# A ring of five state buffers instead of four, and three buffers of low weight parts instead of four

### Which function is being tuned?

```python
x = jnp.einsum('ed,bld->bel', in_proj_w, hidden_states)
...
delta = softplus(einsum('er,brl->bel', dt_proj_w, dt_lo) + dt_proj_b)
A = -jnp.exp(A_log)
def step(state, xs):
    d_t, B_t, C_t, u_t = xs
    dA = jnp.exp(d_t[..., None] * A)
    state = state * dA + (d_t * u_t)[..., None] * B_t[:, None, :]
    y_t = jnp.einsum('ben,bn->be', state, C_t)
    return (state, y_t)
...
y = (y + D * u) * silu(z)
...
x = x + mixer(ctx_1024, layernorm(x))
n = layernorm(x)
x = x + einsum('bsh,dh->bsd', silu(n @ w_gate.T) * (n @ w_up.T), w_down)
```

### Which lines change?

The ring `st` has five buffers instead of four; as 16 is no multiple of 5, the buffer of a state is counted through all units, not from each unit's start, and the wait ahead of the input product is worked out for the state that stood five places before. `wlow` has three buffers instead of four, counted through all tiles in the same way; the loads before the first tile are three instead of four, and each later load is issued three tiles before its use instead of four. Both kinds of buffer are of one size, so the memory used is the same.

```diff
-SBUFS = 4
+SBUFS = 5
 STORE_JP = 4
-LOWS = 4
+LOWS = 3
...
+        def ring(u, n):
+
+            return st[(NST * u + n) % SBUFS]
...
-                        if jp < LOWS // 2:
-                            for tile in range(2 * jp, 2 * jp + 2):
+                        if jp < 2:
+                            for tile in range(2 * jp, min(2 * jp + 2, LOWS)):
                                 sp.wait_ge(low_stored[tile], 16)
                                 sp.dma_start(wlow[tile][:].bitcast(F32), low_parts[tile]).then_inc(wlow_loaded[tile], 16)
...
-                pe.wait_ge(wlow_loaded[tile % LOWS], 16 * (HT // LOWS * v + tile // LOWS + 1))
+                low = (HT * v + tile) % LOWS
+                pe.wait_ge(wlow_loaded[low], 16 * ((HT * v + tile) // LOWS + 1))
...
-                    act.dma_start(wlow[tile % LOWS][:].bitcast(F32), low_parts[(tile + LOWS) % HT]
-                                  ).then_inc(wlow_loaded[tile % LOWS], 16)
+                    act.dma_start(wlow[g % LOWS][:].bitcast(F32), low_parts[(tile + LOWS) % HT]
+                                  ).then_inc(wlow_loaded[g % LOWS], 16)
...
-                if NST * u + n < NST + SBUFS:
-                    wait(dve, tallied, NST * u + n - SBUFS + 1)
-                elif n % 2 == 0:
-                    wait(dve, paired, PAIRS * (u - 1) + n // 2 - 1)
-                elif n == 3:
-                    wait(dve, added, u - 1)
+                w, m = divmod(NST * u + n - SBUFS, NST)
+                if w < 1:
+                    wait(dve, tallied, NST * w + m + 1)
+                elif m % 2 == 0:
+                    dve.wait_ge(paired, PAIRS * (w - 1) + m // 2 + 1)
+                elif m == NST - 1:
+                    dve.wait_ge(added, w)
                 else:
-                    wait(dve, summed, 16 * ((PAIRS - 1) * (u - 1) + ((n - 3) // 2 if n > 3 else 0)))
-                nc.vector.tensor_tensor(st[n % SBUFS][:], ps_du[:],
+                    dve.wait_ge(summed, 16 * ((PAIRS - 1) * (w - 1) + m // 2 + 1))
+                nc.vector.tensor_tensor(ring(u, n)[:], ps_du[:],
                                         brow[n // 2 % 2][:, n % 2:n % 2 + 1, :].broadcast_to([P, ET, L]),
                                         ALU.mult).then_inc(input_ready, 1)
```

More of the change, by code:

```diff
@@ L511, in tally @@
                     mm = nc.tensor.matmul(ps[TILE_BANK[i]][:], ident[:],
-                                          st[n % SBUFS][:, 2 * i:2 * i + 2, :].rearrange("p e t -> p (e t)"),
+                                          ring(0, n)[:, 2 * i:2 * i + 2, :].rearrange("p e t -> p (e t)"),
                                           start=False, stop=(n == NST - 1))
@@ L562, in feed @@
                         products = ((whigh[:, tile, cols], xhigh), (whigh[:, tile, cols], xlow),
-                                    (wlow[tile % LOWS][:, cols], xhigh))
+                                    (wlow[low][:, cols], xhigh))
                         for m, (weights, data) in enumerate(products):
@@ L944, in scale @@
                 pool.wait_ge(scanned, 2 * (NST * u + n + 1))
-                s = st[n % SBUFS]
+                s = ring(u, n)
                 if h == 0:
@@ L954, in pair @@
                 pool.wait_ge(scaled, NST * u + 2 * jp + 2)
-                s = st[(2 * jp + 1) % SBUFS]
-                nc.gpsimd.tensor_tensor(s[:], s[:], st[2 * jp % SBUFS][:], ALU.add).then_inc(paired, 1)
+                s = ring(u, 2 * jp + 1)
+                nc.gpsimd.tensor_tensor(s[:], s[:], ring(u, 2 * jp)[:], ALU.add).then_inc(paired, 1)
             def add(u, h, jp):
```

### What does the profiler show before the change?

How to read it: one execution, slowest core, us unless ns; L and a number is a source line. 1 busy time by engine, 2 the same in 40 slices (tenths; PEclk the granted TensorE clock), 3 DMA queues, 4 the chain that set the end, 5 groups by cost and what they waited for, 6 DMA issues and landing times.

```text
span 834.7 us, 11569 instructions
## 1 busy us (share of the span) xinstructions
PE 731.2 (88%) x4036; PEld 538.9 (65%) x4036; DVE 677.2 (81%) x1015; ACT 448.8 (54%) x959; POOL 624.8 (75%) x445
## 2 busy tenths in 40 slices
PE   3286665999899989998899899999999799999997
PEld 2132244778568855886488747875787578858883
DVE  3799999999998999999998899999989976732221
ACT  5768846873477546763677356745774544302010
POOL 3689968888899997888999888899999875660000
PEclk8596987999999999999999999999999999999999
DMA  8557649988658954997488657876697665723410
GB/s 318 170 178 262 235 169 325 289 244 293 170 127 256 279 173 106 254 273 240 119 225 249 222 139 198 231 276 173 173 251 230 177 187 170 237 75 129 149 52 25
DMA packets 61466, 167.93 MB, mean 201 GB/s; under 512 B 6992, under 2 KB 9424, under 8 KB 61408
## 3 DMA queue, kind: packets, MB, share of 16 engines
q1 hardware_dynamic: 36496, 76.48, 27.6%
q10 hardware_dynamic: 17856, 65.02, 22.9%
q0 software_dynamic: 7056, 25.69, 16.4%
HBM read 126.53 MB, written 14.94 MB: 169 GB/s over the span
## 4 chain that ended last, share of the span: by engine, by line
PE 34%; DVE 24%; POOL 22%; ACT 9%; issue 6%; DMA 4%; SPq 0%; ACTq 0%; POOLq 0%; DVEq 0%
PE ps L565 17%; PE ps L545 12%; POOL st L949 10%; DVE st L1153 9%; DVE st L1134 5%; POOL st L956 5%; DVE st L1148 3%; ACT ps_da L775 3%; DMA acc<-st 2%; POOL acc L967 1%; POOL gate L987 1%; DMA ahead_x<-gu 1%; POOL acc L970 1%; PE ps L483 1%; DVE gu L1193 1%
## 5 line engine op out<-in xcount | busy, mean ns | idle before, releaser
L949 POOL TENSOR_TENSOR st<-st,crow 128x1024 f32<-128x1024 f32 x128 | 313.3, 2457 | 42.7 <-DVE st L1153 37.6
L565 PE MATMUL ps<-xhigh,whigh 128*128 128x256 f32 x1024 | 310.7, 303 | 10.2 <-DVE gu L1199 6.3
L775 ACT ACTIVATE ps_da<-delta,decay 128x255 f32<-128x255 f32 (+1 forms) x512 | 220.4, 469 | 148.6 <-DVE st L1153 87.8
L565 PE MATMUL ps<-xhigh,wlow 128*128 128x256 f32 x1024 | 287.9, 281 | 0.0
L565 PE MATMUL ps<-xlow,whigh 128*128 128x256 f32 x1024 | 287.9, 281 | 0.0
L545 PE MATMUL ps<-wd,gu 128*128 128x512 f32 x512 | 239.4, 603 | 12.1 <-DVE gu L1199 7.6
L565 PEld LDWEIGHTS ps<-xhigh,whigh 128*128 128x128 f32 x1024 | 193.9, 189 | 33.8 <-DVE gu L1199 17.6
L565 PEld LDWEIGHTS ps<-xlow,whigh 128*128 128x128 f32 x1024 | 194.0, 189 | 11.1 <-issue 11.0
L565 PEld LDWEIGHTS ps<-xhigh,wlow 128*128 128x128 f32 x1024 | 193.7, 189 | 0.0
L1153 DVE TENSOR_TENSOR_SCAN st<-ps_da,carry,st 128x256 f32<-128x256 f32 x256 | 174.8, 733 | 0.9
L545 PEld LDWEIGHTS ps<-wd,gu 128*128 128x128 f32 x512 | 91.8, 192 | 110.0 <-issue 95.2
(11 more groups left out here) (96 smaller groups left out, 606.1 us busy)
## 6 DMA issues: line engine op xcount, KB each, us to landing
wlow<-low_parts ACTq DMA_DIRECT2D x124, 512.0 KB, 4.9
acc<-st POOLq DMA_DIRECT2D x49, 512.0 KB, 7.9
brow<-bc_rows SPq DMA_DIRECT2D x64, 256.0 KB, 6.2
crow<-bc_rows SPq DMA_DIRECT2D x64, 256.0 KB, 3.8
xch<-in_x SPq DMA_DIRECT2D x4, 1024.0 KB, 8.6
wd<-in_w_gu SPq DMA_DIRECT2D x8, 512.0 KB, 8.4
low_parts<-wd SPq DMA_DIRECT2D x8, 512.0 KB, 5.4
x<-in_x SPq DMA_DIRECT2D x8, 512.0 KB, 7.3
```

The costliest lines, as they stand in the source:

```text
L565: mm = nc.tensor.matmul(bank[:, i * L:(i + 1) * L], weights, data[:, k, :], start=(k == 0 and m == 0), stop=(k == DT - 1 and m == 2))
L775: a = nc.scalar.activation(ps_da[i][:, e, 1 - h:], delta[h][:, et, 1 - h:], ACT.Exp, scale=decay[:, et, n:n + 1])
L949: nc.gpsimd.tensor_tensor(s[:], s[:], crow[n // 2 % 2][:, n % 2:n % 2 + 1, :].broadcast_to([P, ET, L]), ALU.mult).then_inc(scaled, 1)
```

### How fast was the old version?

| | before |
|---|---|
| time, median of 3 | 838.5 us (838.45 to 838.97) |
| profiled execution | 836.71 us, span 834.7 us |
| mean granted clock of TensorE | 0.955 |
| busy: PE matmul | 731.2 us (88%) |
| busy: DVE (VectorE) | 677.2 us (81%) |
| busy: POOL (GpSimd) | 624.8 us (75%) |
| busy: ACT (ScalarE) | 448.8 us (54%) |
| chain that ended last | PE 34%, DVE 24%, POOL 22%, ACT 9%, issue 6%, DMA 4% |

### What did the forecast say?

TensorE, VectorE and GpSimd share the limit, each busy 79 to 81 of 86 us. A gain of 1 to 2.5 us against 0.5 to 1 us added makes about 1 us less: 837.4 us, range 833.8 to 841.0.

### Faster or slower?

New time over old: 1.0084, so slower.

The changed kernel takes 844.7 us (median of 5, 842.87 to 851.43) against 838.5 us, a ratio of 1.0084 with a 95% interval from 1.0056 to 1.0112: slower. The profiled execution took 843.95 us, its span is 841.8 us.

A forecast was written before the change was run, and what follows sets the result against it.

The forecast's parts named there:

- the room between a reload and its use: Low-part reloads, three buffers: two tiles remain, about 11.4 us of matmuls, against landings of 5.0 us median, 11.5 at most.
- The term that was put at 0.5 to 1 us: Three low buffers: reloads start one tile later, adding about 0.5 to 1 us for the slowest landings.
- The forecast of the slower outcome: ScalarE issues reloads late behind scans; TensorE stalls 1 us in some six units: about 844 us; chance of slower 0.22.
- The fifth state buffer: Removes VectorE's 6.9 us of slot waits before input products, much of it off the path; 1 to 2.5 us gained.

### Why the prediction missed the loss

**Forecast and outcome.** The forecast was about 1 us less than before, 837.4 us in a range from 833.8 to 841.0; the change took 844.7 us against 838.5 (ratio 1.0084, 1.0056 to 1.0112).

**The main cause.** With three low buffers a reload of the low weight parts is issued one tile later, and in part of the tiles it lands after TensorE is ready for it. TensorE waited 11.3 us for low parts in the changed kernel against 1.2 us before. Three low buffers alone, with four state buffers, took 845.3 us against 840.27 us (ratio 1.0062, 1.0038 to 1.0086) with 10.4 us of this wait; five state buffers with four low ones (the room made by letting the last hidden tile use the high weights of the tile before it) took 838.14 us against 840.27 (0.9984, 0.9968 to 1.0000) with 0.3 us of it. When each reload was halved to 256 KB, the changed kernel took 833.74 us, 0.9933 of before, and the old one 834.96 us, 0.9951, so that no loss was left that these intervals (0.9907 to 0.9958 and 0.9932 to 0.9969) would show.

**The step that failed: the room between a reload and its use.** The prediction took a chain row, `PE ps L565 x48`, 5.70 us, for one tile, and reckoned two tiles as 11.4 us of matmuls, about the slowest landing (11.5 us); from this it priced the smaller buffer count at 0.5 to 1 us. The row is two tiles. The page of the kernel before has three groups of 1,024 matmuls for 128 tiles, hence 24 matmuls a tile, and its chain has rows of 24 as well:

```profile
L565 PE MATMUL ps<-xhigh,whigh 128*128 128x256 f32 x1024 | 310.7, 303 | 10.2 <-DVE gu L1199 6.3
...
L565 PE MATMUL ps<-xhigh,wlow 128*128 128x256 f32 x1024 | 287.9, 281 | 0.0
L565 PE MATMUL ps<-xlow,whigh 128*128 128x256 f32 x1024 | 287.9, 281 | 0.0
```

```profile
717.28 2.83 PE ps L565 x24
```

Two tiles are therefore the 5.70 us of the row itself, half of what was reckoned. Other matmuls and waits beside them bring the stretch from the freeing tile to the using one to a median of 10.0 us, where it had been 14.0, but it went down to 5.5 us (8.3 before) and was under 11.4 us in 90 of 125 places. A landing of 5.0 us in the median fits even the shortest; one of 8 to 11 us does not. The kernel before had 28 landings over 7.5 us among 124, and its longer room hid all but one. The term that was put at 0.5 to 1 us measured 5.2 us (0.62%) with three low buffers alone. That 11.4 us is near the median stretch is chance: the sum left out the other work between the tiles and took one room for all of them.

**The forecast of the slower outcome had nearly the right time by another way.** The prediction named 844 us for it, by ScalarE issuing reloads late behind its scans, with 1 us of stall in each of six units. Of the 17 loads that TensorE began on as soon as they had landed, ScalarE was late, by 0.66 to 1.67 us, in five; 12 were issued within 0.1 us of the end of the tile. What came last in those was the landing itself, 6.3 to 10.4 us. In idle time, an estimate from these five loads is that about 2.8 of the 11.3 us would have gone without ScalarE's delay (for each load the smaller of the delay and of TensorE's wait). The way was real, then, but the smaller part of the wait; that the time came out within 1 us of the 844 is luck.

**How long a load of 512 KB takes.** The same reload landed in 3.0 us at best, 4.8 in the median and 10.9 at most, with the DMA engines 75% busy in a window of one unit at 210 GB/s. The Trainium skill, page "SBUF — State Buffer", section "The DMA setup-cost knee", gives a fixed part of about 2 us and a rate of 436 GB/s for one transfer, in a fit that it calls an approximation; an estimate by that page is 2 + 524,288 / 436,000 = 3.2 us, and 2.6 us for half. The trace agrees with it for the best landings, 3.0 us and, with half loads, 2.5 us; the median and the tail are what a load costs among other transfers here, and a buffer count has to cover those.

**The fifth state buffer fits its forecast.** The prediction bounded its gain by 6.9 us of waits for a free buffer and let 1 to 2.5 us reach the end. The waits fell to nothing (0.3 us of idle time left), and with four low buffers the fifth state buffer gave 0.16%, 1.3 us, with an interval from a gain of 0.32% to none. With four state buffers and the same memory edit the ratio was 1.0004 (0.9988 to 1.0020), so a gain is likely and not shown beyond doubt. By these figures most of the 6.9 us did lie off the path.

**How far the waits reach the end.** With three low buffers alone TensorE waited 9.2 us more for low parts (10.4 less 1.2), and the time rose by 0.62% of 840 us, 5.2 us: by these two figures, the waits of one profile and the median times, a little over half of the waits reached the end. The two parts measured alone add up to 0.46% and the change took 0.84% (0.56 to 1.12); their intervals overlap, and whether the parts act on each other stays open.

**What is chance.** The two profiles differ by 7.1 us. Ahead of any reload TensorE was busy for 2.85 us more with the same 49 matmuls in the changed one, at a granted clock of 0.75 against 1.00; two tiles later about 1.6 us of that delay were left. From 141.5 to 151.5 us the clock was 1.00 in the profile of the old kernel and 0.66 in that of the changed one. Four other executions with different numbers of buffers or half loads showed 0.83 to 0.84 there, and so did the old kernel with only its last tile's high weights shared, at 0.83. In these executions it does not go with the buffer counts; the medians of several runs, not this pair of profiles, give the size of the loss.

### What carries over to other kernels?

To take a buffer from a ring of loads, measure the stretch between the release of a buffer and its next use after the change, tile by tile, and hold it against the slow tail of the landings under load, not the median; a load that waits for nothing today may be hidden by the very buffer that is taken. Count how many operations a row of a merged chain holds before its time is used as that of one tile. Memory given to a ring whose waits lie off the path (6.9 us of waits for 1.3 us) is badly paid with a buffer that covers landings on it.

### What did the runs show of the hardware beyond that?

Traffic has a price even where the loads that make it are hardly waited for. With each reload cut to 256 KB, the kernel with four and four buffers took 834.96 us against 839.82 us (ratio 0.9951, 0.9932 to 0.9969), although it had waited for low parts for 1.2 us only. The page of that run shows the other transfers landing sooner; the DMA issues of a kernel (size, median us to landing), first the kernel before, then this one:

```profile
acc<-st POOLq DMA_DIRECT2D x49, 512.0 KB, 7.9
brow<-bc_rows SPq DMA_DIRECT2D x64, 256.0 KB, 6.2
```

```profile
acc<-st POOLq DMA_DIRECT2D x49, 512.0 KB, 6.3
brow<-bc_rows SPq DMA_DIRECT2D x64, 256.0 KB, 4.7
```

The accumulating store landed in 6.3 us instead of 7.9, and VectorE's wait for a state buffer fell from 6.9 to 0.2 us with four buffers: lighter traffic removed the same wait as the fifth buffer. GpSimd's own wait for this store, ahead of its last add of a unit (L967), fell from 7.8 to 3.9 us. How the 0.5% divides among the transfers was not tried.
